# Two-layer recurrent block: transposes of the probabilities placed directly behind the scores of a step

**Profiler page.** One profiled execution on the slowest core, in us unless ns is written; L12 is line 12 of the kernel. 1 busy time (PEld: TensorE's weight loads), 2 busy tenths in 40 slices (PEclk: granted clock), 3 DMA queues, 4 the chain that ended last, 5 costly groups with the idle time before them and its releaser, 6 DMA issues.

```text
span 3538.3 us, 57311 instructions
## 1 busy us (share of the span) xinstructions
PE 3333.5 (94%) x21024; PEld 2760.0 (78%) x21024; DVE 2297.2 (65%) x4837; ACT 2363.0 (67%) x4354; POOL 1256.0 (35%) x1431
## 2 busy tenths in 40 slices
PE   5899999999999997999879999999999999979998
PEld 3799999999999996744358999999999999966443
DVE  4666656666665676788456666666666656767883
ACT  2577777777777784177626777777777777823774
POOL 2543343434334321333225343433334342132431
PEclk8999999999999998799979999999999999987999
DMA  4211110111111010000022110111111110100001
GB/s 161 72 31 39 28 43 19 46 28 39 35 32 40 22 63 33 13 16 16 23 92 77 26 43 25 46 31 31 38 29 41 30 40 22 57 33 14 16 16 45
DMA packets 75959, 137.01 MB, mean 39 GB/s; under 512 B 14274, under 2 KB 14788, under 8 KB 75172
## 3 DMA queue, kind: packets, MB, share of 16 engines
q1 hardware_dynamic: 73316, 128.11, 13.0%
q10 hardware_dynamic: 2368, 5.24, 0.4%
HBM read 76.29 MB, written 9.83 MB: 24 GB/s over the span
## 4 chain that ended last, share of the span: by engine, by line
PE 83%; DVE 5%; ACT 5%; issue 3%; POOL 2%; DMA 1%; POOLq 0%; DVEq 0%; SPq 0%; ACTq 0%
PE psum L233 20%; PE psum L235 20%; PE psum L234 20%; PE psum L884 11%; PE psum L1036 4%; PE psum L1014 3%; ACT p L1320 3%; PE psum L995 2%; PE psum L1005 1%; PE psum L1049 1%; DVE nm L1661 1%; DVE junk L1658 1%; DVE xn L1491 0%; DMA pr_x<-in_x 0%; POOL k_st L652 0%
## 5 line engine op out<-in xcount | busy, mean ns | idle before, releaser
L1526 DVE TENSOR_TENSOR pT_lo<-psum,pT_hi 128x512 fp32r<-128x512 f32 (+1 forms) x1024 | 591.6, 619 | 484.4 <-ACT pT_hi L1242 477.4
L1234 ACT ACTIVATE probs<-probs,stat 128x896 f32<-128x896 f32 x512 | 535.7, 1046 | 203.6 <-DVE stat L1518 202.5
L1228 ACT ACTIVATE probs<-psum,stat 128x896 f32<-128x896 f32 x512 | 518.5, 1013 | 101.1 <-DVE stat L1512 100.8
L1512 DVE TENSOR_REDUCE stat<-psum 128x1 f32<-128x896 f32 x512 | 558.9, 1092 | 17.6
L1242 ACT ACTIVATE pT_hi<-psum 128x512 fp32r<-128x512 f32 (+1 forms) x1024 | 500.1, 544 | 65.5 <-PE psum L884 60.3
L233 PE MATMUL psum<-pT_hi,v_lo 128*128 128x256 f32 x1792 | 499.4, 279 | 7.6 <-issue 7.6
L235 PE MATMUL psum<-pT_hi,v_hi 128*128 128x256 f32 x1792 | 499.4, 279 | 0.0
L234 PE MATMUL psum<-pT_lo,v_hi 128*128 128x256 f32 x1792 | 498.1, 278 | 0.0
L884 PE MATMUL psum<-ident,probs 128*128 128x128 f32 x3584 | 475.4, 273 | 0.2
L605 POOL TENSOR_TENSOR qT_lo<-q_f,qT_hi 128x512 fp32r<-128x512 f32 x128 | 166.3, 1299 | 855.2 <-ACT qT_hi L1159 855.2
L233 PE MATMUL psum<-kT_hi,qT_lo 128*128 128x512 f32 (+1 forms) x1024 | 416.6, 407 | 13.3 <-ACT probs L1228 4.8
(11 more groups left out here) (228 smaller groups left out, 6909.2 us busy)
## 6 DMA issues: line engine op xcount, KB each, us to landing
swp<-raw SPq DMA_DIRECT2D x320, 128.0 KB, 2.4
w_st<-in_wq SPq DMA_DIRECT2D x64, 256.0 KB, 2.7
w_st<-in_wo SPq DMA_DIRECT2D x64, 256.0 KB, 2.7
pr_x<-in_x SPq DMA_DIRECT2D x1, 4096.0 KB, 14.0
xn<-in_x ACTq DMA_DIRECT2D x2, 2048.0 KB, 9.3
w_st<-in_wk SPq DMA_DIRECT2D x16, 256.0 KB, 2.6
w_st<-in_wv SPq DMA_DIRECT2D x16, 256.0 KB, 2.6
g_scratch<-xn SPq DMA_DIRECT2D x2, 2048.0 KB, 7.4
```

Of the source, the lines that this page charges most:

```text
L1228: act.activation(probs[:, t % 3, :], psum[:, 2 * (t % 2):2 * (t % 2) + 2, :] .rearrange("p a n -> p (a n)")[:, 0:KEYS], ACT.Exp, bias=stat ...
L1234: act.activation(probs[:, t % 3, :], probs[:, t % 3, :], ACT.Copy, scale=stat[:, 2, t % 4:t % 4 + 1])\
L1512: dve.tensor_reduce(stat[:, 0, t % 4:t % 4 + 1], psum[:, 2 * (t % 2):2 * (t % 2) + 2, :] .rearrange("p a n -> p (a n)")[:, 0:KEYS], AX.X, ...
L1526: dve.tensor_tensor(pT_lo[dst], psum[:, TA + k, 0:n * P].rearrange("p (k n) -> p k n", k=n), pT_hi[dst].bitcast(F), ALU.subtract).then_inc ...
```

**Timings so far.**

- median of three runs: 3542.34 us (3541.32 to 3545.69)
- the profiled execution's own time: 3540.04 us
- span in its profile: 3538.3 us
- TensorE matmuls (PE): 3333.5 us busy, 94%
- TensorE weight loads (PEld): 2760.0 us, 78%
- VectorE (DVE): 2297.2 us, 65%
- ScalarE (ACT): 2363.0 us, 67%
- GpSimd (POOL): 1256.0 us, 35%
- transposes, L884: 3584 matmuls, 475.4 us
- copies to `pT_hi`, L1242: 1024, mean 544 ns
- remainders to `pT_lo`, L1526: 1024, mean 619 ns

**Computes.**

```python
q = q * cos + _rotate_half(q) * sin
k = k * cos + _rotate_half(k) * sin
k = jnp.repeat(k, H // KV, axis=1)
v = jnp.repeat(v, H // KV, axis=1)
scores = jnp.einsum('bhqd,bhkd->bhqk', q, k) / jnp.sqrt(jnp.asarray(D, q.dtype))
band = jnp.abs(i - j) < WINDOW            # WINDOW = 128
scores = jnp.where(band[None, None], -jnp.inf, scores)
attn = jax.nn.softmax(scores, axis=-1)
out = jnp.einsum('bhqk,bhkd->bhqd', attn, v)
out = out.transpose(0, 2, 1, 3).reshape(B, S, H * D)
return out @ Wo.T
```

**Patch.** The call of `transposes(t - 2)` in TensorE's loop moves from the end of a step to the place right behind `scores(t)`. Nothing else changes: the loops of the other engines, all waits, buffers and instructions are the same.

```diff
                 for t in range(LAST + 1):
                     if t < NS:
                         scores(t)
+                    if 2 <= t < NS + 2:
+                        transposes(t - 2)
                     u = oproj_at(t)
                     c, part = pv_parts(t)
                     if u is not None:
                         oproj(u)
                     if c is not None:
                         pv(c, part)
                     if v_step(t) is not None:
                         v_fills(v_step(t))
                     if t in LUMP_AT:
                         lump(LUMP_AT[t])
-                    if 2 <= t < NS + 2:
-                        transposes(t - 2)
```

**Predicted.** TensorE was taken to bound the first layer's attention: 344 waits of 0.8 us, 275 us, on top of 3542 us give 3817 us. Predicted was 3815 us, with 8 chances in 10 for 3735 to 3885 us.

**After the run.** Slower: a run takes 8.6% more time than it did.

The changed kernel takes 3846.24 us (3844.7 to 3849.5), against 3543.07 us for the kernel before in the same comparison: 303 us slower, a ratio of 1.0856, 95% interval 1.0837 to 1.0875. The forecast was 3815 us, in a range of 3735 to 3885 us.

What follows compares the result with a forecast made beforehand.

Steps and rivals of the forecast that it cites:

- the main mechanism: First layer's attention: transposes right behind the scores wait for their banks, evacuated behind o_hi or the raw copy; 275 us.
- TensorE bounds the stage and has nothing to win there: First layer's attention: TensorE is busy 200 of 200 us at full clock, with next to no idle time to win.
- The number of waits: TensorE's transposes: 127 even steps in each of two batches and 45 odd steps with a preparation, 344 waits.
- The size of a wait: Transposes behind scores: 0.55 us for the first bank, some 0.2 us for the second, about 0.8 us with latency.
- ScalarE's own round: ScalarE, later in light pairs of steps, may add a little; where already late, a wait may be shorter.
- The way to the other side: ScalarE and VectorE evacuate during the scores and nothing waits; time stays at 3542 us; the same time got 2%.

**Why the prediction was right, and what was off in its sum.**

The direction, the main mechanism and the range held; 3815 us was forecast and 3846.24 measured, 275 us of loss against 303.

**The main cause.** TensorE waits in 344 steps for VectorE to write the remainder of the last transposes, which alone frees their PSUM banks. Before, the copies of a step's transposes were followed by scores, a product with the values (1.03 us or more) and often a preparation (2.75 us) before TensorE needed the bank again; now, between the end of a product or preparation and the next use of the bank, there are only the scores, 1.22 us. ScalarE and VectorE can't be earlier, as in even steps their copies of the transposes stand behind the copy of that product, and in steps with a preparation behind its raw copy. With TensorE's changed order kept and only ScalarE's and VectorE's order altered, so that the first bank is evacuated ahead of those copies, the kernel took 3567.8 us: all but 23 of the 303 us came back. With the evacuation put ahead in odd steps alone it took 3756.9 us, with 256 waits in place of 344.

The Trainium skill, in PSUM — Partial Sum Buffer, section "Engine vs sequencer instructions", says that the queues of ScalarE and VectorE are strict first in, first out, and that matmuls start and complete in program order. The trace agrees: the copy to `pT_hi` came 0.49 us behind the start of a raw copy that had just waited 1.60 us for TensorE, though the transposes it reads were long done. In Perfetto Trace Analysis, section "Optimization Strategy", the Trainium skill says that the same gap repeated on the engine that should be saturated can mean too little buffer space. Here the 344 gaps are of that kind, but a change of order with the same two banks took nearly all of them away.

**TensorE bounds the stage and has nothing to win there.** Right: it was busy for 200 of 200 us before and is busy for some 183 now, at a clock of 1.00 both times. The sum put any other cost at nothing, though; some 16 us of slightly wider spacing between matmuls came on top of the waits.

**The number of waits.** 127 even steps in each batch and 45 odd ones with a preparation were forecast, 344 in all, and the list of waits has 344. The 254 even ones are all there. Of the 90 odd ones two don't wait, those of step 1 of each batch, since no transposes have used the banks yet; two others do, at the end of each batch behind an odd step without a preparation, since no scores are left to stand ahead of the last transposes. That the total agrees to the last wait is luck.

**The size of a wait: the term that was off.** It was forecast as 0.8 us, made of 0.55 us for the first bank and 0.2 us for the second, with a small latency. Measured were 0.72 us behind a product and about 0.94 us behind a preparation, all of it at the first bank. That the mean of all waits, 287 us / 344 = 0.83 us, lies so close to 0.8 is luck in part: the wait for the first bank was put too short, and the one for the second, which doesn't occur, stood in for what was lacking. The waits make 12 of the 28 us by which the forecast loss was short, and the spacing the other 16. Four things made the difference in a wait, with T for the end of the product or preparation:

- The first bank holds four of the seven blocks, and its remainder takes 0.69 us (the mean of the 128x512 form is 691 ns), not half of 1.16 us; TensorE starts 0.15 us behind that.
- The scores cover 1.22 us and not 1.31: the matmul behind a group of transposes is recorded with some 0.09 us more until the next one starts, and that one is now the first of the product.
- Behind `o_hi` the copy to `pT_hi` starts at T+0.48 us and not at T+0.64, where it had been waiting for the transposes themselves. Behind a raw copy it starts at T+0.69. So the two cases differ by 0.2 us and were taken as one.
- The second bank doesn't wait: it is free at T+2.47 behind a preparation (765.80 + 1.15), and TensorE, late already, reaches it at T+2.54 (2.16 + 0.38 for four transposes).

**ScalarE's own round.** It was said that it may add a little. In the changed kernel it doesn't show: ScalarE waits for TensorE more than before (the raw copies 312.2 us against 155.2). It does matter where only half of the transposes move: with them behind the scores in odd steps alone the kernel took 3640.4 us, 95 us over the kernel before. In 58 places TensorE waited some 1.05 us, 61 us in all, and in 56 of these ScalarE was still scaling when the first bank was full.

**The way to the other side.** It was said that the time would stay at 3542 us if ScalarE and VectorE evacuated the earlier transposes at once, during the scores. ScalarE's and VectorE's order prevents it. When that order is altered, the kernel comes within 23 us of the kernel before.

**What to carry to other kernels.**

When work on the bounding engine moves, look at what frees its output buffer, and count what the engine has to do between the last instruction which the freeing chain waits for and the next use of the buffer. Here that fell from 2.3 us or more to 1.2 us, against a chain of about 2 us. The order on the evacuating engines is part of the schedule: producing earlier cost 303 us here, and 23 us once they also evacuated earlier, and their copies have to stand in the order in which TensorE now makes their inputs. Take durations by shape, as a group's mean hides that the bank that is needed first is also the larger one.

**What the runs showed of the hardware.**

- Matmuls in a row start 0.18 us (384 columns) and 0.114 us (256 columns) apart but are recorded with 0.34 and 0.28 us. Each gap in the records is thus some 0.16 us shorter than the time lost: 233.9 us of recorded idle time in 344 waits are 233.9 + 344 x 0.16 = 289 us of delay, where the distances between starts give about 287.
- The first split matmul behind a group of transposes is recorded with about 0.09 us more until the next starts, whatever it is: 0.32 us instead of 0.23 for scores before the change (703.02 to 703.34), 0.20 instead of 0.118 for a product after it (767.35 to 767.55). This isn't a price of the switch: its own recorded start lies only 0.03 us behind that of the last transpose, where transposes start 0.11 us apart, so that the two differences nearly cancel.
- At a full granted clock the matmuls of a product that stands behind its transposes start 0.118 us apart and not 0.114. No run here tells why; the copies of those transposes now run at the same time as the product.
